# Four layers on graph pairs: the first x ahead of the loads, every queue in a new order, and fewer idle matmuls

## The chip, the cores and the metric

The kernel runs on all 8 cores of one Trainium2 chip (two dies of four cores). Each core works on its own 16 of 128 graphs and the cores don't exchange anything. The metric is the device time in microseconds (us) of the slowest core.

The engines are called by their names in the profile: PE is TensorE, PEld its weight loads, DVE is VectorE, ACT is ScalarE, POOL is GpSimd, SP is SyncE, which issues every DMA of this kernel.

## The reference

x is 128 graphs x 128 nodes x 256 features, adj is 128 x 128 x 128. Four layers follow each other, each with a LayerNorm and a ReLU ahead and a residual sum behind:

```python
h = relu(layernorm(x)); x = x + L0(h, adj)   # 3 hops: H += Xk @ Wk[k] + bk[k]; Xk = transition @ Xk
h = relu(layernorm(x)); x = x + L1(h, adj)   # graph attention: softmax over masked scores, elu
h = relu(layernorm(x)); x = x + L2(h, adj)   # three graph convolutions, adj @ (x @ W) + b
h = relu(layernorm(x)); x = x + L3(h, nodemask, adj, adj)  # 8-head attention, + 0.33 adj + 0.33 exp(-adj), @ W_out
```

In L0 the transition is `adj * exp(leaky_relu(sj + si + ab))`, divided by its row sums, where sj and si are two attention logits of `X @ Wv + bv`.

## The kernel before

**Tiling.** A core's 16 graphs are worked in 8 pairs (n = 1 to 8), 128 nodes on the 128 partitions, both graphs side by side. All the math is float32. The large weight products are done with three matmuls per product: the weight and the activation are each split into a high part (an ACT copy to a rounded type, "hi") and the rest (a subtraction, "lo"), and hi x lo, lo x hi and hi x hi are summed in PSUM.

**Stages of a pair.** L0: `f_stats0`, `f_apply0` (DVE norm), `f_transpose0` (PE), `f_h0` (ACT), `f_h0_lo` (DVE), `f_hop2_hi/lo`, `f_logits0`, `f_exp0` (ACT), `f_transition` (DVE), `f_trans_T`, `f_hop1`, `f_agg1`, `f_hop0`, `f_agg0`, `f_hops` and `f_x1` (DVE, giving x1). L1: `f_stats1` to `f_wh_hi/lo`, `f_logits1`, `f_maxima1`, `f_exp1` (ACT), `f_att1` (DVE), `f_attend1` (PE), `f_x2`. L2: `f_aggregate`, `f_first`, `s_support_a`, `s_second`, `s_support_b`, `s_third`. L3: `s_queries`, `s_keys`, `s_values`, `s_dots`, `s_exps`, `s_transpose_p`, `s_attend`, `s_project`, and `store`.

**Order.** Each engine has a hand-written list of calls (in the block of its name), which it executes strictly in that order; every step waits on semaphores for its inputs and for the buffers it overwrites. Pairs overlap, so the list of PE holds steps of up to four pairs in turn. The table `BANK` says which of the 8 PSUM banks each step's tile of each pair takes. In a PE call such as `f_hop2_hi(3, c0=1, x1=1)` the named arguments are steps that must have been done because they used that bank.

**Loads.** SP issues all DMAs from one list. `load_x(n)` for n > 3 waits for x1(n - 3), `load_adj(n)` for n > 2 for the transition of n - 2, `load_adj_t(n)` for n > 3 for three steps of n - 3. `load_masks` has two DMAs: the mask broadcast to all partitions (L298, 256 KB) and `mask_col_u8` (L299), one byte per element, 128 x 16 of them. Weights are loaded raw into areas that later hold activations (wq, wk, wv in `area_a`; wout in `area_c`); `high_part(w)` on ACT (its copy is L509) and `low_part(w)` on DVE (L1010) split them.

**Small products at the start.** `biases` (PE, six matmul instructions; DVE copies them) spreads three bias rows over the partitions, `attention0`, `attention_constant` and `attention1` (8, 4 and 8 matmuls of two columns) make the attention columns that are appended to k2 and w1. `keep_clock(count)` issues that many matmuls of 128 x 512 on zeros into a bank which nobody reads. PE's list begins:

```python
keep_clock(WARM_UP)            # 4
pe.wait_ge(sem["const_set"], 3)
biases()
keep_clock(8)
attention0()
f_transpose0(1)
attention_constant(bias_rows=1)
attention1()
f_hop2_hi(1, att0=1)
```

Of the kernel before, what the change touches and what calls it, by code (L numbers as in the profile page):

```python
# [4 lines left out]
def build(nc, x, adj, adj_t, nodemask, att_cols, l0_wv_t, l0_wk, l0_bk, l1_w, l1_w_t,  # L5
# [8 lines left out]
    GRAPHS, N, D = x.shape  # L14
# [23 lines left out]
    with ctx:  # L38
# [96 lines left out]
        def as_chunks(area, start, width):  # L135
# [23 lines left out]
            "TRANS_T": (7, 0, 7, 7, 3, 5, 5, 6),  # L159
# [26 lines left out]
            "warm": (6,),  # L186
# [74 lines left out]
        def _(sp):  # L261
# [44 lines left out]
            load_bias_rows()  # L306
# [7 lines left out]
            load_weight("k0")  # L314
            load_x(2)
            load_adj(1)
            load_adj_t(1)
            load_weight("g1")
            load_x(3)
# [12 lines left out]
            load_masks()  # L332
            load_x(5)
            load_adj(5)
            load_adj(6)
            load_x(6)
            load_adj(7)
            load_adj_t(4)
            load_x(7)
            load_adj(8)  # L340
            load_x(8)
            load_adj_t(5)
            store(1)
            load_adj_t(6)
            load_adj_t(7)
            store(2)
            store(3)
            load_adj_t(8)
# [8 lines left out]
        def _(gp):  # L357
# [1912 lines left out]
```

## Time and profile before

| | |
|---|---|
| median of 3 runs | 305.43 us (305.1 to 305.77) |
| the profiled execution | 306.96 us |
| its slowest core (core 1), first to last instruction | 305.0 us |
| the other cores | 301.3 to 303.7 us |
| PE busy | 296.2 us, 97% of the span |
| DVE, ACT, POOL busy | 237.9, 193.5, 88.2 us |
| chain that ended last | PE 87%, DMA 5%, DVE 4% |
| loaded and stored by DMA | 11.49 MB |

The page's busy times are of core 1. Its strip of 40 slices (7.6 us each) shows PE busy in tenths as `8898989999999999999999999999999999999995`, DVE as `1549999999997797799889745787897878547984` and the DMA engines as `4970652101120000010001000100010001010002`: the loads of the weights lie in the first five slices, the rest of the span has little DMA. Busy is no measure of speed: a matmul at half the clock is as busy as one at the full clock. Timeline rows are of one core and merge equal neighbours: start, duration from first start to last end, engine, line, operation, out<-in, shape, count, and in brackets the idle time before and who ended it.

### The profile page before, as it was taken

The numbers are of one execution on the slowest core, as the hardware profiler recorded it, in microseconds if no ns is written. First come the engines' busy times: TensorE is split into PE (matmuls) and PEld (weight loads), VectorE is DVE, ScalarE is ACT, GpSimd is POOL, SyncE is SP. The second block draws the span as 40 slices with busy tenths as digits, with TensorE's granted clock in tenths as the row PEclk, the third lists the DMA queues.
The fourth block names the chain that finished last, engine by engine and source line by source line (L and its number), as shares of the span: only waits on it lengthen the run. The fifth ranks groups of instructions, "written<-read, shape, count | busy, mean of one in ns | idle before, by whom it ended". The sixth has DMA issues, their size and how long they took to land.

```text
span 305.0 us, 7287 instructions; the slowest of 8 cores (301.3 to 305.0 us)
## 1 busy us (share of the span) xinstructions
PE 296.2 (97%) x2426; PEld 274.2 (90%) x2426; DVE 237.9 (78%) x889; ACT 193.5 (63%) x630; POOL 88.2 (29%) x114
## 2 busy tenths in 40 slices
PE   8898989999999999999999999999999999999995
PEld 3696979898999999999999999999999999999895
DVE  1549999999997797799889745787897878547984
ACT  2235777477885697568368676584685796428671
POOL 1101112214363181023603420244350535122021
PEclk9999999999999999999999999999999999999999
DMA  4970652101120000010001000100010001010002
GB/s 91 273 239 3 184 91 55 52 3 40 31 53 3 2 18 2 0 56 0 19 0 38 1 2 0 46 9 2 3 35 2 2 0 35 2 38 0 2 0 73
DMA packets 14895, 11.49 MB, mean 38 GB/s; under 512 B 2949, under 2 KB 13962, under 8 KB 14858
## 3 DMA queue, kind: packets, MB, share of 16 engines
q1 hardware_dynamic: 14858, 11.03, 13.2%
q8 instruction: 20, 0.33, 0.5%
q14 instruction: 17, 0.14, 0.2%
HBM read 8.93 MB, written 2.10 MB: 36 GB/s over the span
## 4 chain that ended last, share of the span: by engine, by line
PE 87%; DMA 5%; DVE 4%; ACT 1%; issue 1%; SPq 1%; POOL 0%; DVEq 0%; ACTq 0%
PE ps L1560 78%; PE ps L1863 5%; PE ps L1574 3%; DMA area_a<-l_wqkv 2%; DMA x<-x 2%; DVE stats L958 1%; DVE hn L971 1%; PE ps L1731 1%; PE ps L1670 0%; PE ps L1692 0%; ACT ps L550 0%; DVE h_lo L982 0%; POOL rstd L365 0%; ACT wv_hi L509 0%; DVE edge L1030 0%
## 5 line engine op out<-in xcount | busy, mean ns | idle before, releaser
L679 ACT ACTIVATE area_a<-ps,row_max 128x128 f32<-128x128 f32 x128 | 45.6, 393 | 14.7 <-DVE row_max L1158 14.6
L365 POOL TENSOR_TENSOR rstd<-veps,expo 128x2 f32<-128x2 f32 x32 | 24.4, 765 | 81.6 <-DVE veps L966 81.4
L1158 DVE CUSTOM_DVE_ANT_0 ps<-penalty,ps 128x128 f32<-128x128 f32 x128 | 32.7, 324 | 3.9 <-PE ps L1560 3.8
L679 ACT ACTIVATION_READ_ACCUMULATOR area_a<-ps,row_max 128x1 f32 x128 | 29.7, 232 | 0.0
L407 POOL TENSOR_TENSOR area_a<-area_a,inv_exps 128x512 f32<-128x512 f32 x16 | 17.4, 1090 | 40.2 <-DVE inv_exps L1164 39.9
L1560 PE MATMUL ps<-k_lo,h_hi 128*128 128x256 f32 (+1 forms) x96 | 27.9, 300 | 0.0
L1560 PE MATMUL ps<-k_hi,h_hi 128*128 128x256 f32 (+1 forms) x96 | 27.2, 292 | 0.0
L403 POOL TENSOR_TENSOR x_biased<-x,bias_rows 128x512 f32<-128x512 f32 x8 | 10.5, 1318 | 55.8 <-DVE x L1189 55.5
L958 DVE BATCH_NORM_STATS2 stats<-x 128x6 f32<-128x256 f32 x64 | 23.9, 414 | 2.8 <-DMA x<-x 2.6
L1560 PE MATMUL ps<-k_hi,h_lo 128*128 128x256 f32 (+1 forms) x96 | 25.2, 307 | 0.0
L1175 DVE TENSOR_TENSOR area_b<-ps,bias_T 128x512 f32<-128x512 f32 x32 | 21.2, 685 | 3.7 <-PE ps L1863 3.6
L982 DVE SCALAR_TENSOR_TENSOR h_lo<-ps,h_hi 128x512 fp32r<-128x512 f32 x24 | 16.5, 687 | 7.3 <-ACT h_hi L651 5.0
L1560 PEld LDWEIGHTS ps<-k_lo,h_hi 128*128 128x128 f32 x96 | 19.3, 201 | 0.2
L1122 DVE TENSOR_TENSOR y_lo<-y,y_hi 128x256 fp32r<-128x256 f32 x32 | 15.9, 534 | 4.5 <-ACT y L630 4.4
L971 DVE TENSOR_SCALAR hn<-x,mv,rstd 128x256 f32<-128x256 f32 x48 | 18.2, 426 | 1.3 <-POOL rstd L365 0.9
L1560 PEld LDWEIGHTS ps<-k_hi,h_hi 128*128 128x128 f32 x96 | 19.2, 200 | 0.1
L1863 PE MATMUL ps<-ident,area_a 128*128 128x128 f32 x128 | 18.2, 274 | 0.0
L1158 DVE DVE_READ_ACCUMULATOR2_ANT row_max<- 128x1 f32 x128 | 18.1, 141 | 0.0
L1560 PEld LDWEIGHTS ps<-k_hi,h_lo 128*128 128x128 f32 x96 | 17.6, 202 | 0.4 <-DVE zt_lo L1115 0.2
L1560 PE MATMUL ps<-g_lo,y_hi 128*128 128x256 f32 x64 | 16.7, 293 | 0.0
L1560 PE MATMUL ps<-area_c 64*128 64x128 f32 x256 | 16.4, 278 | 0.1
L1560 PE MATMUL ps<-wout_lo,ot_hi 128*128 128x256 f32 x64 | 16.5, 292 | 0.0
(168 smaller groups left out, 945.6 us busy)
## 6 DMA issues: line engine op xcount, KB each, us to landing
x<-x SPq DMA_DIRECT2D x8, 256.0 KB, 5.3
out_x<-x SPq DMA_DIRECT2D x8, 256.0 KB, 2.2
area_a<-l_wqkv SPq DMA_DIRECT2D x3, 512.0 KB, 8.8
adj_ij<-adj SPq DMA_DIRECT2D x8, 128.0 KB, 4.3
adj_ji<-adj_t SPq DMA_DIRECT2D x8, 128.0 KB, 3.0
area_b<-l_wk SPq DMA_DIRECT2D x3, 256.0 KB, 7.5
area_c<-l_w SPq DMA_DIRECT2D x2, 256.0 KB, 7.1
area_c<-l_wout SPq DMA_DIRECT2D x1, 512.0 KB, 7.2
```

What stands on the lines that cost most here:

```text
L365: gp.tensor_tensor(rstd[k][n % 2][:, :], veps[k][n % 2][:, :], expo[:, :], ALU.pow).then_inc(sem[f"rstd{k}"], 1)
L403: gp.tensor_tensor(x3_biased[:, :, :], x3[:, :, :], per_graph(bout_bc), ALU.add).then_inc(sem["x3_biased"], 1)
L407: gp.tensor_tensor(half(exps, q), half(exps, q), half(inv_exps, q).unsqueeze(2).broadcast_to([P, HALF, N]), ALU.mult)\
L679: e = act.activation(half(exps, q)[:, i, :], bank(f"dots{q}", n)[:, i * N:(i + 1) * N], ACT.Exp, bias=half(row_max, q)[:, i:i + 1], scale= ...
L958: b = dve.bn_stats(stats[k][s][:, g, :], src[:, g, :])
L971: dve.tensor_scalar(hn[k][:, g, :], src[:, g, :], mv[k][n % 2][:, g, 0:1], rstd[k][n % 2][:, g:g + 1], ALU.subtract, ALU.mult).then_inc(se ...
L982: dve.scalar_tensor_tensor(low[:, :, :, :].rearrange("p c g n -> p (c g n)"), full, 0.0, high[:, :, :, :].bitcast(fp32).rearrange("p c g n ...
L1122: dve.tensor_tensor(ys[layer][1][:, c, :], y_raw[layer][:, c, :], ys[layer][0][:, c, :].bitcast(fp32), ALU.subtract).then_inc(sem[f"y{laye ...
L1158: last = dve.tensor_tensor_reduce(out=scores, in0=penalty[n % 2][:, q // 2, :], in1=scores, scale=1.0, scalar=CAP, op0=ALU.add, op1=ALU.mi ...
L1175: dve.tensor_tensor(half(attn_T, q), bank(f"PROBS_T{q}", n).rearrange("p (h n) -> p h n", n=N), bias_T[n % 2][:, q // 2, :].unsqueeze(1).b ...
L1560: return pe.matmul(o, lhsT, rhs, start=start, stop=stop, skip_group_check=True)
L1863: last = pe.transpose(bank(f"PROBS_T{q}", n)[:, i * N:(i + 1) * N], half(exps, q)[:, i, :], ident[:, :])
```

## The change

The diff is an exchange of order. What it does:

- **SP.** The list began with the bias rows, columns, k1, x(1), Wv transposed, k2. It now begins with x(1), columns, Wv transposed, k2, x(2), k1, bias rows, k0. Further on, g3, the masks and wout now come ahead of wv, and all of them behind x(4). adj_t(2) is ahead of x(4).
- **PE.** Of the 16 idle matmuls 12 are gone (8 behind `biases`, 4 behind `f_hop0(1)`); the first four stay. `biases` goes behind `f_hop2_lo(1)`, `attention_constant` to the front, `attention1` behind `f_hop1(1)`, `f_transpose0(2)` ahead of `f_hop1(1)`. The rest of the list is exchanged here and there.
- **ACT, DVE, POOL.** The lists are reordered to fit. On ACT, `high_part("wv")` comes behind `f_exp0(3)`, `f_wh(1)`, `f_logits1(1)` and still ahead of `f_exp1(1)`; `high_part` of g3 and wout, and `low_part` of them on DVE, come some 10 to 20 us later. DVE's `biases` goes from the front to behind `f_apply0(2)`.
- **PSUM.** The `BANK` table is new in nearly every entry, and so are the named bank waits of PE. POOL's `masks(n)` waits for bias_T(n - 2) as well.

No step of the computation is added or removed.

```diff
 @@ SP's list
+            load_x(1)
             load_columns()
-            load_weight("k1")
-            load_x(1)
             load_wv_t()
             load_weight("k2")
+            load_x(2)
+            load_weight("k1")
+            load_bias_rows()
+            load_weight("k0")
             load_w1_t()
+            load_adj(1)
             load_weight("w1")
...
             load_adj(2)
-            load_weight("g2")
             load_weight("wq")
-            load_weight("g3")
             load_weight("wk")
+            load_adj_t(2)
             load_x(4)
             load_adj(3)
+            load_weight("g3")
+            load_masks()
+            load_weight("wout")
             load_weight("wv")
-            load_weight("wout")
-            load_adj_t(2)
+            load_x(5)
             load_adj_t(3)
             load_adj(4)
-            load_masks()
-            load_x(5)
 @@ POOL, masks(n)
                 for q in range(4):
                     again(gp, f"row_max{q}", n, 2)
+                again(gp, "bias_T", n, 2)
 @@ ACT's list
-            high_part("g3", D)
-            f_agg1(2)
             f_sup2(3)
             f_row_logit(3)
+            f_exp0(3)
+            f_wh(1)
+            f_logits1(1)
             high_part("wv", INNER)
-            f_exp_adj(1)
-            f_exp0(3)
-            f_logits1(1)
-            f_wh(1)
-            f_h0(4)
             f_exp1(1)
             f_trans_T(3)
+            f_h0(4)
             f_agg1(3)
 @@ DVE's list
+            f_stats0(1)
+            f_apply0(1)
+            attention_bias()
+            low_part("k2", D)
+            attention0_lo()
+            f_h0_lo(1)
+            f_stats0(2)
+            low_part("k1", D)
+            f_apply0(2)
             biases()
-            f_stats0(1)
-            low_part("k1", D)
-            f_apply0(1)
-            attention0_lo()
-            low_part("k2", D)
-            f_h0_lo(1)
-            attention_bias()
+            low_part("k0", D)
+            f_transition(1)
+            low_part("w1", D)
+            f_stats0(3)
+            f_h0_lo(2)
+            low_part("g1", D)
+            f_cap(1)
+            f_apply0(3)
             attention1_lo()
...
             f_maxima1(1)
             f_stats1(2)
+            f_att1(1)
+            low_part("wv", INNER)
+            f_apply1(2)
             f_h0_lo(4)
-            f_att1(1)
-            f_apply1(2)
-            low_part("wv", INNER)
             f_pos(1)
 @@ PE's list
             keep_clock(WARM_UP)
             pe.wait_ge(sem["const_set"], 3)
-            biases()
-            keep_clock(8)
+            attention_constant()
             attention0()
             f_transpose0(1)
-            attention_constant(bias_rows=1)
-            attention1()
-            f_hop2_hi(1, att0=1)
+            f_hop2_hi(1)
             f_hop2_lo(1)
-            f_hop1(1)
-            f_logits0(1, att1_cols=1)
+            biases(c0=1)
+            f_logits0(1)
+            f_transpose0(2, sup2=1)
+            f_hop1(1, h0_lo=1)
+            attention1(bias_rows=1)
+            f_trans_T(1)
             f_hop0(1, sup2=1)
-            keep_clock(4)
-            f_trans_T(1, h0_lo=1)
-            f_transpose0(2, bias_rows=1)
             f_agg1(1)
...
+            f_hop1(3, h1_lo=1)
             f_logits1(1, x1=2)
-            f_hop1(3, sup2=3)
+            f_transpose0(4, wh=1, wh_logits=1)
             f_trans_T(3, trans=3)
-            f_hop0(3, wh=1, wh_logits=1)
+            f_hop0(3, trans_T=2)
             f_agg1(3)
-            f_attend1(1, h0_lo=4)
+            f_attend1(1, sup2=3)
```

## Rows read from the trace of the kernel before

**Rows 1.** Spans of the cores (us from first to last instruction, mean granted clock).

```profile
core 1: 305.0 us, clock 0.998
core 2: 301.3 us, clock 0.994
```

**Rows 2.** Timeline of PE, `f_attend1(1)` on core 1 and on core 2.

```profile
45.53 1.10 PE L1560 MATMUL ps<-wh,edge 128*128 128x256 f32 x4 [0.66 <-DVE edge L1093]
...
41.27 1.10 PE L1560 MATMUL ps<-wh,edge 128*128 128x256 f32 x4 [0.66 <-DVE edge L1093]
```

**Rows 3.** Core 1: stretch, us, busy PE, PEld, DVE, ACT, POOL; clock, DMA share, GB/s.

```profile
100.00:150.00 50.00, 50.00 (x437) 47.95 (x436) 42.64 (x169) 34.44 (x129) 16.38 (x21) 1.00 0.04 12
```

**Rows 4.** Timeline of PE on core 1, 0 to 24 us.

```profile
1.30 1.89 PE L1560 MATMUL ps<-warm 128*128 128x512 bf16 x4 [1.30 <-POOL warm L410]
3.13 1.21 PE L1560 MATMUL ps<-bk_rows,ones 3*128 3x256 f32 x2
...
5.98 3.59 PE L1560 MATMUL ps<-warm 128*128 128x512 bf16 x8
10.38 1.87 PE L1560 MATMUL ps<-cols,x 128*128 128x2 f32 x8 [0.81 <-DMA x<-l_wv_t]
12.58 1.12 PE L1574 MATMUL ps<-ident,hn 128*128 128x128 f32 x4 [0.33 <-DVE hn L971]
...
15.91 0.56 PE L1560 MATMUL ps<-k_lo,h_hi 128*128 128x258 f32 x1
...
20.55 0.35 PE L1560 MATMUL ps<-k_hi,h_lo 128*128 128x256 f32 x1
...
20.98 0.38 PE L1670 MATMUL ps<-ident,sup 128*128 128x128 f32 x2
...
22.62 1.04 PE L1560 MATMUL ps<-warm 128*128 128x512 bf16 x4
24.06 0.41 PE L1692 MATMUL ps<-ident,edge 128*128 128x128 f32 x2 [0.41 <-DVE edge L1039]
```

**Rows 5.** Busy time by stretch on core 4 (columns as in rows 3).

```profile
12.00:15.00 3.00, 3.00 (x17) 3.00 (x16) 1.76 (x6) 1.81 (x4) 0.00 (x0) 0.52 0.83 216
```

**Rows 6.** Timeline of SP's DMA issues, core 1 (start, duration of the issue).

```profile
2.75 0.46 SPq L284 DMA_DIRECT2D x<-x  x1
...
29.66 0.37 SPq L284 DMA_DIRECT2D x<-x  x1
...
35.47 1.02 SPq L299 DMA_DIRECT2D mask_col_u<-nodemask  x1
40.10 3.18 SPq L284 DMA_DIRECT2D x<-x  x1
```

**Rows 7.** DMA issues: size, us to landing; core 1's x(1), wv, column mask, then core 6's mask.

```profile
x<-x SPq DMA_DIRECT2D x1, 256.0 KB, 6.9
...
area_a<-l_wqkv SPq DMA_DIRECT2D x1, 512.0 KB, 7.2
...
mask_col_u<-nodemask SPq DMA_DIRECT2D x1, 2.0 KB, 11.5
...
mask_col_u<-nodemask SPq DMA_DIRECT2D x1, 2.0 KB, 7.6
```

**Rows 8.** Timeline of DVE and ACT on core 1: x1(1), wv_hi, `f_exp1(1)`, `f_att1(1)`.

```profile
28.94 0.69 DVE L1052 SCALAR_TENSOR_TENSOR x<-ps,x 128x512 f32<-128x512 f32 x1
...
37.80 1.06 ACT L509 ACTIVATE wv_hi<-area_a 128x1024 fp32r<-128x1024 f32 x1 [0.59 <-DMA area_a<-l_wqkv]
...
42.53 0.40 ACT L588 ACTIVATE edge<-edge,neg_max 128x128 f32<-128x128 f32 x1
...
44.35 1.03 DVE L1093 TENSOR_SCALAR edge<-edge,inv_sum 128x128 f32<-128x128 f32 x2
```

**Rows 9.** Busy time by stretch on core 1 (columns as in rows 3).

```profile
42.00:43.00 1.00, 1.00 (x11) 1.00 (x10) 0.97 (x4) 0.92 (x4) 0.00 (x0) 1.00 0.24 7
46.00:47.00 1.00, 1.00 (x6) 0.87 (x6) 1.00 (x2) 0.34 (x1) 0.00 (x0) 1.00 0.93 249
```

More of the change, by code:

```diff
@@ L502, in _ @@
             probs(0, 8)
+            bias(8)
             probs(2, 8)
@@ L725, in _ @@
             f_elu(1)
-            high_part("wout", D)
+            f_h1(2)
             f_sup2(4)
-            f_h1(2)
+            f_exp_adj(1)
             f_row_logit(4)
@@ L732, in _ @@
             f_trans_T(4)
+            f_zt(1)
             f_wh(2)
-            f_zt(1)
+            f_agg1(4)
+            high_part("g3", D)
+            f_logits1(2)
             f_h1(3)
-            f_agg1(4)
-            f_logits1(2)
             f_h0(5)
@@ L741, in _ @@
             f_sup2(5)
+            f_exp1(2)
             f_row_logit(5)
+            f_exp0(5)
             s_sup_a(1)
-            f_exp0(5)
-            f_exp1(2)
-            f_h1(4)
+            high_part("wout", D)
             relu_hi(2, 1)
@@ L753, in _ @@
             s_sup_b(1)
+            f_trans_T(5)
             f_exp1(3)
-            f_trans_T(5)
             f_h0(6)
@@ L898, in _ @@
             f_logits1(8)
+            f_exp1(8)
             relu_hi(1, 7)
             relu(1, 7)
-            f_exp1(8)
             s_k_01(6)
@@ L1275, in _ @@
             s_stats3(1)
+            low_part("wout", D)
+            s_apply3(1)
             f_pos(3)
-            f_hops(5)
-            s_apply3(1)
             f_cap(4)
@@ L1335, in _ @@
             f_maxima1(5)
-            f_apply0(8)
+            f_att1(5)
             s_ot_lo(0, 1)
@@ L1425, in _ @@
             s_rsum(1, 4)
-            y_lo(2, 6)
             s_rsum(0, 4)
             s_probs(1, 4)
+            f_maxima1(7)
+            s_h3_lo(5)
+            y_lo(2, 6)
             f_hops(8)
             s_at(3, 4)
+            f_att1(7)
             s_rsum(2, 4)
@@ L1905, in _ @@
+            attention1(bias_rows=1)
+            f_trans_T(1)
             f_hop0(1, sup2=1)
-            keep_clock(4)
-            f_trans_T(1, h0_lo=1)
-            f_transpose0(2, bias_rows=1)
             f_agg1(1)
-            f_hop2_hi(2, sup2=1)
+            f_hop2_hi(2, trans=1, trans_T=1)
             f_agg0(1)
             f_hop2_lo(2)
-            f_logits0(2, h0_lo=2)
-            f_transpose0(3, trans_T=1)
-            f_hop0(2, sup2=2)
+            f_transpose0(3, h0_lo=2)
+            f_logits0(2, bias_rows=1)
@@ L1916, in _ @@
+            f_hop0(2, att1_cols=1)
             f_hop1(2, sup2=2)
-            f_transpose1(1, trans=1)
-            f_trans_T(2, trans=2)
-            f_hop2_hi(3, c0=1, x1=1)
+            f_trans_T(2, sup2=2)
+            f_hop2_hi(3, agg1=1, x1=1)
             f_agg1(2)
+            f_transpose1(1, att0=1)
             f_hop2_lo(3)
             f_agg0(2)
-            f_wh_hi(1, sup2=3, h1_lo=1)
-            f_transpose0(4, agg1=2)
-            f_logits0(3, h0_lo=3)
+            f_logits0(3, sup2=3)
@@ L1953, in _ @@
+            f_hop2_lo(5)
+            s_support_a_hi(1, x1=3)
+            f_wh_hi(3, y1=1, sup2=5)
+            f_logits0(5, sup2=5)
             f_wh_lo(3)
-            f_hop2_lo(5)
-            s_support_a_hi(1, h0_lo=5)
             s_support_a_lo(1)
-            f_logits0(5, y1=1)
-            f_hop1(5, x1=4)
-            s_second(1, sup2=5)
+            f_hop0(5, h1_lo=3)
+            s_second(1, masked1=2)
+            f_attend1(2, x1=4)
             f_transpose1(4, sup_a=1)
-            f_hop0(5, sup2=5)
@@ L1962, in _ @@
-            f_attend1(2, masked1=2)
-            s_support_b_hi(1, trans=5)
-            f_logits1(3, h1_lo=4)
-            f_transpose0(6, y2=1)
+            s_support_b_hi(1, h0_lo=5)
+            f_hop1(5, trans=5)
+            f_logits1(3, y2=1)
             s_support_b_lo(1)
             f_wh_hi(4, wh=3, wh_logits=3)
+            f_trans_T(5, h1_lo=4)
             f_wh_lo(4)
-            f_trans_T(5, x2=2)
-            s_third(1, masked1=3)
+            f_transpose0(6, x2=2)
             f_agg1(5)
-            f_attend1(3, sup_b=1)
+            s_third(1, trans_T=5)
@@ L1981, in _ @@
-            s_queries_hi(1, sup2=6, x2=3)
+            s_queries_hi(1, x3=1, x2=3)
             s_queries_lo(1)
-            f_first_hi(2, zt_lo=2)
+            f_first_hi(2, h3_lo=1)
             f_first_lo(2)
-            f_attend1(4, h3_lo=1)
-            s_values(0, 1, q=1, masked1=4)
+            f_attend1(4, zt_lo=2)
+            s_values(0, 1, q=1)
+            s_support_a_hi(2, trans=6)
+            f_trans_T(6, x1=5)
             s_values(1, 1)
-            f_aggregate(3, x1=5)
-            f_trans_T(6, trans=6)
@@ L1990, in _ @@
-            s_support_a_hi(2, q=1)
+            f_agg1(6)
+            f_aggregate(3, y1=2)
+            f_hop0(6, trans_T=6)
+            f_first_hi(3, masked1=4)
             s_support_a_lo(2)
-            f_first_hi(3, y1=2)
-            f_agg1(6)
-            f_hop0(6, zt_lo=3)
             f_first_lo(3)
-            s_second(2, v=1)
-            f_aggregate(4, sup_a=2)
-            s_keys(1, v=1, trans_T=6)
-            f_transpose1(5, agg1=6)
+            f_transpose1(5, zt_lo=3)
+            s_keys(1, v=1)
@@ L2085, in _ @@
[L2085 to L2088 removed]
+            s_transpose_p(2, 3, exps3=3)
+            f_first_hi(5, zt_lo=5)
+            f_transpose0(8, x3=4)
+            f_first_lo(5)
+            f_wh_hi(7, attn_T2=3, exps1=3)
+            f_wh_lo(7)
+            f_aggregate(6, x4_1=2)
+            s_transpose_p(1, 3, v=3)
+            s_support_a_hi(5, v=3)
+            s_transpose_p(3, 3, exps0=3)
@@ L2107, in _ @@
+            s_support_a_lo(6)
+            s_keys(4, ot1_lo=3, y2=5)
+            s_third(5, trans=8)
+            f_trans_T(8, q=4)
+            s_dots(0, 4, q=4, sup_a=6, ot0_lo=3, k_01=4, k_23=4)
             s_dots(1, 4)
```

823 lines of the change are left out of this document (400 added, 423 removed), and 44 rows, old and new, of the table BANK.

## The prediction

> **What bounds the kernel now.** I read the cores' spans first, then where TensorE (PE) stops having holes, then the chain before that point, and last the DMA queue. Core 1 is the slowest [rows 1]. The first attention product of layer 1, `f_attend1(1)`, starts at 45.53 us on core 1 and at 41.27 us on core 2 [rows 2]. Subtract these from the spans: 305.0 - 45.53 = 259.5 us and 301.3 - 41.27 = 260.0 us. On the other six cores the difference lies between the same bounds, give or take 0.3 us. After that product PE is simply full: 50.00 of 50.00 us in 100 to 150 [rows 3]. So the rest of the kernel is a block of 259.5 us that slides with the start of `f_attend1(1)`, and a change to the first 45 us is worth what it moves this start, almost one to one. A change of order in the block has little to win, since nothing there is idle.
>
> The first 45 us are another kernel. PE does 12 idle matmuls in holes (8 at 5.98 us, 4 at 22.62 us) and runs slowly for long: the same four idle matmuls take 1.89 us at 1.30 us and 1.04 us at 22.62 us, which are the levels of 1.2 and 2.4 GHz; a single product still takes long at 15.91 us and the change comes at 20.55 us [rows 4]. Where a record exists, the granted clock says the same: core 4 has 0.52 in 12 to 15 us, after it had risen earlier and PE then did short work with holes [rows 5]. (Core 1's record begins only with its rise, so its earlier 1.00 is no measurement.)
>
> **The change, early part.** SyncE's queue begins with three bias rows, columns, k1 and only then x(1), whose issue is at 2.75 us [rows 6] and which lands 6.9 us later, at 9.65 us [rows 7]. Now x(1) is first, at about 0.7 us, and the transposed Wv is the second large load, issued at about 1.6 us. I let it take what x(1) took in that place, 6.9 us: it lands at 8.5 us instead of 10.38 us, when `attention0` starts [rows 4]. The eight idle matmuls (3.59 us) vanish into a wait and cost nothing by themselves: that wait is for DMA.
>
> PE now does `attention_constant` and `attention0` before `f_transpose0(1)`. They took 0.85 us (8 small ones in the second take 1.87 us [rows 4], the first has 4) and 1.87 us: 8.5 + 2.7 = 11.2 us against 12.58 us for the transposes. Behind these stood `attention_constant` and `attention1`, until the hop product at 15.91 us: 3.3 us after the transposes' start. Now only the copy to h0_hi is waited for; 1.1 us of transposes and 0.7 us of copy give 13.0 us, 2.9 us earlier. From there to `f_logits0(1)` stood 24 products, 15.91 to 20.98 us, 5.1 us. Now there are 12 at the lower level (2.6 us) and `biases`, which took 3.13 to 5.98 us = 2.85 us there [rows 4]: 5.4 us. `f_logits0(1)` comes at 18.4 us, 2.6 us earlier. The three bias loads are now behind five large ones; issued at about 4 us they need to land by 15.6 us, and x(1), in the same stretch, took 6.9 us. If they came late, PE's queue would stand at `biases`, and DVE's `biases`, k0_lo and the first transition with it. Hop products, `attention1` and the next transposes now lie in the hole that held the last four idle matmuls (3.1 us from 20.98 to 24.06 us); about 3.1 us of work at 2.4 GHz goes there, so without those four nothing is lost if the clock has risen by then. In this trace the rise comes 4.6 us after the first hop product; from 13.0 us that is about 17.6 us. If it comes 2 us later, `f_trans_T(1)` is about 1 us later; I keep that as a bound.
>
> VectorE (DVE) is the bound from here to 45 us. Between `f_logits0(1)` and the first x1 it gets w1_lo, the cap and a small part before the hop sum and loses one normalisation: +0.5 us. x1(1), at 28.94 + 0.69 = 29.6 us [rows 8], comes **2.1 us earlier**, at 27.5 us (bounds 1 to 3.5 us). Without anything else the DVE then reaches `f_att1(1)` 0.6 us sooner still, since g3_lo is moved behind it: -2.8 us altogether.
>
> **The change, SyncE's queue behind x(4).** load_x(4) waits for x1(1) and is issued at 29.66 us [rows 6]. In the kernel before, adj(3) and then wv follow it, and wv lands 7.2 us after its issue [rows 7], at 37.8 us, where wv_hi starts on ScalarE (ACT) [rows 8]: 8.1 us after x1(1). In the changed kernel x(4) is followed by adj(3), g3, **both mask loads, wout, and only then wv**. The second mask load moves 2 KB and lands 11.5 us after its issue at 35.47 us [rows 6, 7], at 47.0 us. While it runs, the rest of the queue stands: in 42 to 43 us the engines move 7 GB/s at a DMA share of 0.24, and 249 GB/s return in 46 to 47 us [rows 9]. The next load, x(5), needs 3.18 us for its issue alone [rows 6]. Today nothing urgent is behind it. In the new order wv is; x(5), adj_t(3) and adj(4) come behind wv and are wanted later still.
>
> Count from x1(1). Four issues of about 0.5 us put the column mask at +1.9 us. With 0.9 MB ahead at the 250 GB/s of [rows 9] its own packets begin at about +5.5 us. In the old trace the queue ahead of it was empty about 4 us after its issue (an estimate, by 1 MB left at that rate), so they last 11.5 - 4 = 7.5 us, of which I take 7: done at +12.5 us. wout and wv are 1 MB, 4 us: wv lands at **+16.5 us** (bounds: +12.6 us with the 7.6 us landing of core 6 [rows 7], +18.6 us if all is simply added to the 8.1 us: 7 us and 3.5 us).
>
> ACT has wv_hi ahead of `f_exp1(1)`, `f_trans_T(3)`, `f_h0(4)` and `f_agg1(3)`; behind these wait `f_att1(1)` on DVE, and `f_agg1(3)` and `f_attend1(1)` on PE. After wv's landing come wv_hi 0.96 us, the exponentials 0.9 us, DVE's reciprocal and scaling 1.2 us [rows 8]: 3.1 us, so `f_attend1(1)` stands at +19.6 us. Today it is at 45.53 - 29.63 = +15.9 us. That is **3.7 us later**, against 2.1 us earlier for x1(1): 1.6 us later in all. PE has by then done the same set of products as in the old kernel when `f_attend1(1)` starts (wh(1), all three hops of pair 3, the transposes of pair 4), so nothing is made up.
>
> **The clock again.** PE runs out of work after `f_hop0(3)`, about 13.4 us after x1(1), and can go on 2.1 us after wv's landing, at +18.6 us: 5 us idle. The old kernel never leaves it idle for over 1 us in this stretch. Core 4 shows a fall after a stretch of short work [rows 5]. When it falls here, PE resumes at 1.2 GHz; the old trace needs 4.6 to 4.8 us of dense products (15.91 to 20.55 us) for the rise, and a share of 1 - 1.04 / 1.89 = 0.45 of that is lost: 2.1 us. Bounds 0 and 2.1 us; I take 2.1 us, as the hole is longer than any in [rows 4].
> The Trainium skill, "TensorE: Matmul & The Clock Gate", section "HAM oscillation", has a kernel whose TensorE is throttled at each DMA wait and starts again cold; by that rule the fall is certain, and it changes the sum by nothing beyond the 2.1 us already taken. It speaks against a wait of this kind, and core 4's row agrees.
>
> **The sum.** -2.1 (early part) + 3.7 (wv) + 2.1 (clock) = +3.7 us. The profiled execution took 306.96 us with a span of 305.0 us, 1.5 us above the median of 305.43 us. On the median: **309.1 us**. Bounds with the wait there: 305.43 - 3.5 - 0.2 = 301.7 us and 305.43 - 1 + 5.8 + 2.1 = 312.3 us. All other moves (banks, order in the full block, wout_lo and g3_lo later on DVE, one more POOL wait on bias_T) I cost at nothing: full PE hides them; without that cover, the two parts are 1.8 us of DVE.
>
> **Rivals.**
> 1. *wv does not wait for the masks.* Then all that stands is the early gain: 305.43 - 2.8 = 302.6 us (301.5 to 304). For it: completion need not follow the queue, and on core 6 the column mask is done after 7.6 us [rows 7]; then wv would be at +12.6 us and hardly late: 303.3 us. Against it: the 7 GB/s of [rows 9] with x(5) in issue. The Trainium skill, "DMA: Bandwidth & Descriptors", section "Queues, rings and completion order", says that completion is not first in, first out per issuing engine; taken for itself that is this rival. The same section has each engine take its descriptors in ring order, which the trace bears out more. Chance 0.36.
> 2. *wv is late but the clock stays.* 305.43 + 1.6 = 307.0 us. It decides from the length of the hole; chance 0.17.
> 3. *The early gain is lost since PE starts cold.* The rise comes after `f_trans_T(1)` and nothing of 2.1 us is left, while wv is on time: about 305.4 us. Against it: dense work begins earlier than before. Chance 0.05.
>
> My forecast has 0.42. **Chances:** faster by over 0.2% (about what a measurement of this kernel can tell from no change) 0.36, within 0.2% 0.05, slower 0.59. The range holds rival 1's centre and most of the forecast's spread: 302.4 to 311.0 us. Slower cases alone: 306.5 to 311.0 us.
>
> **What would show it.** x1(1) near 27.5 us on the slowest core; in SyncE's rows a long issue of wout right behind the column mask; ACT's wv_hi waiting several us for l_wqkv, starting at 43 to 45 us; a PE hole of about 5 us ahead of `f_agg1(3)`, then a granted clock of 0.5 for some us; span minus start of `f_attend1(1)` 259.5 us, plus about 2 us of clock. If wv_hi starts by 40 us, the forecast is wrong and rival 1 right. If the difference is not near 259.5 us on cores whose clock stayed, the full block was not as neutral as I hold it.

## The result and the profile after

| | before | after |
|---|---|---|
| median, us (range, runs) | 305.36 (305.1 to 305.77, 4) | **315.83** (313.44 to 316.65, 4) |
| ratio | | 1.0329, 95% interval 1.0271 to 1.0387 |
| the profiled execution, us | 306.96 | 315.48 |
| span of its slowest core, us | 305.0 (core 1) | 313.7 (core 3) |

The change costs 10.5 us. The forecast was 309.1 us: slower, as it came, and in part by the chain that was named, but by far too little. 315.83 us lies outside the range of 302.4 to 311.0 us.

From the page of the changed kernel (core 3): busy time, the strips of PE and its clock, and the shares of the chain that ended last.

```profile
PE 296.2 (94%) x2414; PEld 275.7 (88%) x2414; DVE 237.1 (76%) x889; ACT 192.9 (61%) x630; POOL 89.3 (28%) x114
...
PE   3999946999999999999999999999999999999996
...
PEclk9999996999999999999999999999999999999999
...
PE 79%; DVE 7%; DMA 5%; ACT 3%; SPq 3%; issue 2%; DVEq 0%; ACTq 0%
```

PE is busy for the same 296.2 us as before, although 12 idle matmuls (3.59 + 1.04 = 4.6 us in [rows 4]) are gone. What is new are the 4 and the 6 in its strip (39 to 55 us), and a clock of 0.6 in the second of these slices. SP's queue now has 3% of the chain.

Spans and clocks of three cores (the answer to [rows 1]):

```profile
core 3: 313.7 us, clock 0.989
...
core 6: 307.9 us, clock 1.000
core 7: 300.9 us, clock 1.000
```

Eight cores ran one program, and they differ by 12.8 us. Two things set where a core lies: when its clock first rose, and how long it waited for wv.

Timeline of PE on core 3, 0 to 54 us (the answer to [rows 2] and [rows 4]):

```profile
6.84 0.99 PE L1561 MATMUL ps<-cols 128*128 128x2 f32 x4 [3.65 <-DMA x<-l_wv_t]
...
9.40 1.09 PE L1575 MATMUL ps<-ident,hn 128*128 128x128 f32 x4
11.27 0.55 PE L1561 MATMUL ps<-k_lo,h_hi 128*128 128x258 f32 x1 [0.78 <-ACT h_hi L529]
...
14.12 1.22 PE L1561 MATMUL ps<-bk_rows,ones 3*128 3x256 f32 x2
15.14 1.91 PE L1561 MATMUL ps<-x,ones 1*128 1x256 f32 x4
16.98 0.69 PE L1671 MATMUL ps<-ident,sup 128*128 128x128 f32 x2
...
22.44 0.67 PE L1693 MATMUL ps<-ident,edge 128*128 128x128 f32 x2
...
24.82 0.41 PE L1561 MATMUL ps<-k_hi,h_lo 128*128 128x256 f32 x1
...
25.25 0.31 PE L1561 MATMUL ps<-k_hi,h_hi 128*128 128x256 f32 x1
...
49.40 2.08 PE L1561 MATMUL ps<-sup,trans_T 128*128 128x256 f32 x4 [6.14 <-ACT trans_T L510]
51.27 1.68 PE L1561 MATMUL ps<-wh,edge 128*128 128x256 f32 x4
```

The first transposes stand at 9.40 us (12.58 us before) and `f_logits0(1)` at 16.98 us (20.98 us). Then the lead melts: the first `f_trans_T` is at 22.44 us, and PE stays at the lower level until a product of 128x256 goes from 0.41 to 0.31 us at 25.25 us. Before `f_agg1(3)` PE is idle for 6.14 us, and `f_attend1(1)` starts at 51.27 us.

On core 7 the same six bias matmuls take 0.80 and 1.02 us instead of 1.22 and 1.91 us, so its clock rose there (first two rows); its `f_logits0(1)` and first `f_trans_T` follow:

```profile
13.72 0.80 PE L1561 MATMUL ps<-bk_rows,ones 3*128 3x256 f32 x2
14.36 1.02 PE L1561 MATMUL ps<-x,ones 1*128 1x256 f32 x4
15.31 0.43 PE L1671 MATMUL ps<-ident,sup 128*128 128x128 f32 x2
...
18.44 0.44 PE L1693 MATMUL ps<-ident,edge 128*128 128x128 f32 x2
```

The other cores tell the same by the length of single products (0.41 or 0.42 us at the lower level, 0.28 us at the upper). In the kernel before, the rise comes 2.9 to 4.9 us after the first hop product on all eight cores. In the changed kernel it comes 3 us after it on core 7, 9 us after on cores 0, 2 and 5, and 14 to 15 us after on cores 1, 3, 4 and 6.

SP's issues on core 3 (the answer to [rows 6]), from adj(3), right behind x(4) at 29.80 us, to x(5):

```profile
30.21 0.47 SPq L288 DMA_DIRECT2D adj_ij<-adj  x1
30.72 0.47 SPq L266 DMA_DIRECT2D hn<-l_w  x1
31.23 0.47 SPq L298 DMA_DIRECT2D mask_u<-nodemask  x1
31.74 0.43 SPq L299 DMA_DIRECT2D mask_col_u<-nodemask  x1
32.22 5.57 SPq L266 DMA_DIRECT2D area_c<-l_wout  x1
37.83 1.65 SPq L266 DMA_DIRECT2D area_a<-l_wqkv  x1
39.97 0.37 SPq L284 DMA_DIRECT2D x<-x  x1
```

Their times to landing, and the packets from 29 to 41 us (the answer to [rows 7]):

```profile
DMA packets 3138, 1.11 MB, mean 93 GB/s; under 512 B 2060, under 2 KB 3009, under 8 KB 3137
...
area_c<-l_wout SPq DMA_DIRECT2D x1, 512.0 KB, 13.7
area_a<-l_wqkv SPq DMA_DIRECT2D x1, 512.0 KB, 9.4
...
mask_col_u<-nodemask SPq DMA_DIRECT2D x1, 2.0 KB, 10.7
```

Two thirds of the packets, 2060, are under 512 B; the column mask has 128 x 16 = 2048 elements of one byte. It lands at 31.74 + 10.7 = 42.4 us, wout, issued behind it, at 45.9 us, and wv at 47.2 us.

On every core wv lands after the column mask. The mask takes 9.0 to 10.7 us on cores 0 to 4 and 8.4, 7.4 and 5.9 us on cores 5, 6 and 7.

DVE and ACT on core 3 (the answer to [rows 8]): x1(1), wv_hi, `trans_T(3)`.

```profile
29.09 0.69 DVE L1053 SCALAR_TENSOR_TENSOR x<-ps,x 128x512 f32<-128x512 f32 x1
...
47.26 1.06 ACT L510 ACTIVATE wv_hi<-area_a 128x1024 fp32r<-128x1024 f32 x1 [6.10 <-DMA area_a<-l_wqkv]
48.99 0.36 ACT L510 ACTIVATE trans_T<-ps 128x256 f32<-128x256 f32 x1
```

Stretches of core 3 (columns as in rows 3; the answer to [rows 9]):

```profile
37.00:38.00 1.00, 1.00 (x8) 0.95 (x9) 1.00 (x3) 0.74 (x3) 0.91 (x1) 1.00 0.21 0
...
45.00:48.00 3.00, 0.00 (x0) 0.00 (x0) 0.00 (x0) 0.74 (x1) 0.00 (x0) 0.63 0.40 132
48.00:51.00 3.00, 1.60 (x4) 1.33 (x5) 1.85 (x5) 1.83 (x7) 0.00 (x0) 0.50 0.01 3
51.00:54.00 3.00, 3.00 (x17) 2.62 (x16) 1.56 (x4) 1.57 (x3) 0.00 (x0) 0.74 0.03 5
54.00:57.00 3.00, 3.00 (x24) 2.76 (x23) 2.78 (x10) 2.00 (x6) 0.00 (x0) 1.00 0.00 0
```

While the column mask runs, 0 GB/s flow at a DMA share of 0.21 (37 to 38 us). PE is empty in 45 to 48 us, the granted clock falls within that hole, is 0.50 after it and 1.00 again from 54 us. On core 5 the clock falls behind a hole of 2.25 us (0.42 us for one product); on core 6 it stays at 1.00 behind one of 1.42 us. Core 5:

```profile
43.12 1.15 PE L1561 MATMUL ps<-sup,trans_T 128*128 128x256 f32 x4 [2.25 <-ACT trans_T L510]
...
46.21 0.42 PE L1561 MATMUL ps<-k_lo,h_hi 128*128 128x258 f32 x1
```

For every core I took the end of x1(1), the start of wv_hi and that of `f_attend1(1)`, both counted from x1(1), and the block (span minus start of `f_attend1(1)`):

| | x1(1), us | wv_hi at x1(1) + | `f_attend1(1)` at x1(1) + | block, us |
|---|---|---|---|---|
| before, 8 cores | 25.4 to 29.6 | 7.4 to 9.2 | 15.9 (two cores 16.1 and 16.8) | 259.3 to 260.0 |
| after, core 3 | 29.8 | 17.5 | 21.5 | 262.4 |
| after, cores 0, 1, 2, 4 | 27.9 to 30.1 | 15.2 to 17.3 | 19.2 to 21.3 | 262.6 to 264.4 |
| after, core 5 | 27.4 | 13.6 | 16.7 | 263.2 |
| after, core 6 | 30.3 | 12.8 | 15.9 | 261.7 |
| after, core 7 (wv_hi doesn't wait) | 24.5 | 11.3 | 14.6 | 261.8 |

### The profile page after: what moved, and what is told of

Its sections match the earlier page's. It is cut to its first block, busy times and chain, and to the rows that moved or that the text cites. A ratio compares the mean times of both kernels' runs of the same rounds, so it can differ in the third digit from the quotient of the medians.

```text
span 313.7 us, 7259 instructions; the slowest of 8 cores (300.9 to 313.7 us)
## 1 busy us (share of the span) xinstructions
PE 296.2 (94%) x2414; PEld 275.7 (88%) x2414; DVE 237.1 (76%) x889; ACT 192.9 (61%) x630; POOL 89.3 (28%) x114
## 3 DMA queue, kind: packets, MB, share of 16 engines
q1 hardware_dynamic: 14858, 11.03, 12.3%
## 4 chain that ended last, share of the span: by engine, by line
PE 79%; DVE 7%; DMA 5%; ACT 3%; SPq 3%; issue 2%; DVEq 0%; ACTq 0%
PE ps L1561 71%; PE ps L1864 4%; PE ps L1575 3%; DMA area_a<-l_wqkv 3%; SPq L266 2%; ACT area_a L680 2%; DMA x<-l_wv_t 2%; DVE stats L959 1%; DVE hn L972 1%; DVE x L1053 1%; DVE ps L1048 1%; DVE h_lo L983 0%; PE ps L1671 0%; PE ps L1693 0%; DVE mv L964 0%
## 5 line engine op out<-in xcount | busy, mean ns | idle before, releaser
L365 POOL TENSOR_TENSOR rstd<-veps,expo 128x2 f32<-128x2 f32 x32 | 25.6, 803 | 127.1 <-DVE veps L967 126.8
L680 ACT ACTIVATION_READ_ACCUMULATOR area_a<-ps,row_max 128x1 f32 x128 | 31.1, 243 | 0.0
L408 POOL TENSOR_TENSOR area_a<-area_a,inv_exps 128x512 f32<-128x512 f32 x16 | 17.6, 1102 | 35.2 <-DVE inv_exps L1165 35.2
L1561 PE MATMUL ps<-k_hi,h_lo 128*128 128x256 f32 (+1 forms) x96 | 26.3, 315 | 0.0
L972 DVE TENSOR_SCALAR hn<-x,mv,rstd 128x256 f32<-128x256 f32 x48 | 19.8, 458 | 5.1 <-POOL rstd L365 4.8
L1561 PEld LDWEIGHTS ps<-k_hi,h_hi 128*128 128x128 f32 x96 | 19.9, 207 | 0.1
L1561 PE MATMUL ps<-wout_lo,ot_hi 128*128 128x256 f32 x64 | 16.7, 295 | 0.0
L1575 PE MATMUL ps<-ident,hn 128*128 128x128 f32 x96 | 15.8, 287 | 0.9 <-DVE hn L972 0.9
L1561 PEld LDWEIGHTS ps<-area_c 64*128 64x128 f32 x256 | 15.0, 188 | 1.6 <-issue 1.4
## 6 DMA issues: line engine op xcount, KB each, us to landing
area_c<-l_wout SPq DMA_DIRECT2D x1, 512.0 KB, 13.7
```

The lines of the kernel that those rows point to most:

```text
L365: gp.tensor_tensor(rstd[k][n % 2][:, :], veps[k][n % 2][:, :], expo[:, :], ALU.pow).then_inc(sem[f"rstd{k}"], 1)
L408: gp.tensor_tensor(half(exps, q), half(exps, q), half(inv_exps, q).unsqueeze(2).broadcast_to([P, HALF, N]), ALU.mult)\
L680: e = act.activation(half(exps, q)[:, i, :], bank(f"dots{q}", n)[:, i * N:(i + 1) * N], ACT.Exp, bias=half(row_max, q)[:, i:i + 1], scale= ...
L972: dve.tensor_scalar(hn[k][:, g, :], src[:, g, :], mv[k][n % 2][:, g, 0:1], rstd[k][n % 2][:, g:g + 1], ALU.subtract, ALU.mult).then_inc(se ...
L1561: return pe.matmul(o, lhsT, rhs, start=start, stop=stop, skip_group_check=True)
L1575: last = pe.transpose(o[:, at:at + N], hn[k][:, g, c * P:(c + 1) * P], ident[:, :])
```

## The experiments

In "measured", a ratio is that to the kernel before, run on the same chip, with its 95% interval. Unless a diff says otherwise, the kernel is the changed one.

**wv back in front.**

```diff
             load_adj(3)
+            load_weight("wv")
             load_weight("g3")
-            load_masks()
             load_weight("wout")
-            load_weight("wv")
+            load_masks()
             load_x(5)
```

> The changed kernel with wv right behind adj(3) on SyncE's queue, and g3, wout and both masks behind it; nothing else differs. Theory (wv waits for the column mask, ScalarE stands, TensorE runs empty and its clock falls): wv_hi starts about 8 us after x1(1) as in the old kernel, no TensorE hole over 1 us, no fall, f_attend1(1) 15 to 16 us after x1(1) instead of 21.5; the slowest core about 307 us in span, a median near 308.5 us. Rival (the loss is mostly the cold start and the new order of the full block): the hole goes but the median stays above 312 us.

Measured: 308.85 us against 306.18, ratio 1.009 (1.0063 to 1.0116). On all eight cores wv_hi runs without a wait, 11.3 us after x1(1) in ACT's own order, `f_attend1(1)` is at +14.6 us, and the mean clock is 0.999 or 1.000. So the late wv costs 1.0329 - 1.009 = 2.4% of the time, 7 us, the fall of the clock included. What is left is still 0.9% slower than before: the block is 261.6 to 261.8 us, and x1(1) comes at 25.0 to 30.4 us, on the slowest cores no earlier than before. That is not the 302.6 us which I gave for wv on time.

**Only the column mask behind wv.**

```diff
             load_weight("g3")
-            load_masks()
+            load_mask_rows()
             load_weight("wout")
             load_weight("wv")
+            load_mask_columns()
             load_x(5)
```

> The changed kernel with only the second mask load (one byte per element, 2 KB) moved behind wv; mask rows (256 KB), g3 and wout stay ahead of wv. Theory (the column mask alone is the plug): wv lands 11 to 13 us after x1(1) instead of 17.5, f_attend1(1) 15 to 16.5 us after it, no fall of the clock; median 308 to 310 us. Rival (bytes ahead or the broadcast of the mask rows delay wv): wv still lands 15 us or more after x1(1), median above 312 us.

Measured: 309.51 us against 306.18, 1.0093 (1.0061 to 1.0125). With g3, the 256 KB of the row mask and wout still ahead, wv_hi waits 1.9 us at most and starts at +11.3 to +13.3 us, and no clock falls. The 2 KB of the column mask are the plug, the rest of the queue ahead of wv is nearly free.

**The old kernel with the masks ahead of wv.**

```diff
             load_adj(3)
+            load_masks()
             load_weight("wv")
...
             load_adj(4)
-            load_masks()
             load_x(5)
```

> The old kernel with one difference: both mask loads are issued between adj(3) and wv. Theory: wv lands some 15 to 16 us after x1(1) instead of 8.1, TensorE has a hole of 4 to 6 us and its clock falls; f_attend1(1) 3.5 to 5 us later, and 2 us for the clock: median 310 to 313 us. Rival (masks cost little where the rest of the order isn't changed): within 1 us of 305.4 us.

Measured: 313.57 us against 306.18, 1.0244 (1.0226 to 1.0261). This edit alone costs the old kernel 2.4%; `f_attend1(1)` comes 5 to 9 us later after x1(1), more than the 3.5 to 5 us expected. Core 2, on ACT, then PE, then SP:

```profile
43.30 1.06 ACT L509 ACTIVATE wv_hi<-area_a 128x1024 fp32r<-128x1024 f32 x1 [8.32 <-DMA area_a<-l_wqkv]
...
47.25 0.66 PE L1692 MATMUL ps<-ident,edge 128*128 128x128 f32 x2 [7.29 <-DVE edge L1039]
...
30.70 4.20 SPq L266 DMA_DIRECT2D area_a<-l_wqkv  x1
```

wv's issue, right behind the mask, takes 4.20 us. ACT waits 8.32 us and PE 7.29 us, longer than in the changed kernel although wv lands earlier after x1(1) (+13.1 to +15.9 us): in the old order of ACT `f_exp0(3)` stands behind wv_hi, so `f_trans_T(3)` and, behind it on PE, `f_hop0(3)` wait as well. On core 2 `f_attend1(1)` starts 8.7 us behind wv_hi, on core 3 of the changed kernel 4.0 us: the new order of ACT makes such a wait cheaper. The block stays at 259.2 to 260.2 us, the old value, so the larger block of the changed kernel belongs to its other orders and not to a wait.

**Twenty idle matmuls in the place of the hole.** `keep_clock` takes the bank to write as a second argument here.

```diff
             f_hop0(3, trans_T=2)
+            keep_clock(20, ps[:, 0, :])
             f_agg1(3)
```

> The changed kernel with 20 idle matmuls of 512 columns on zeros (4.3 us at 2.4 GHz) between f_hop0(3) and f_agg1(3), where TensorE waits for ScalarE; wv is as late as before. Theory (the fall of the clock has a price of its own, about 2 to 3 us on the cores with the long hole): those cores keep 2.4 GHz, the median falls to 312.5 to 313.8 us. Rival (the wait for wv is the whole loss and the fall costs nothing): 315.8 us, or more where the idle matmuls outlast the wait.

Measured: 312.96 us against 306.18, 1.0219 (1.0192 to 1.0246). No clock falls (0.998 to 1.000) and the block is 261.6 to 261.8 us on all cores, the value without a fall. The edit has a cost of its own: seven cores have `f_attend1(1)` at +18.5 us however early wv was (wv_hi at +11.8 to +15.2 us), so there PE was held by the idle matmuls. On core 1 wv was the last to come (wv_hi at +16.2 us) and `f_attend1(1)` follows 3.1 us behind its start. In the changed kernel, on the cores whose clock fell most, it follows 4.0 us behind. A fall is thus worth 0.9 us there and 262.4 - 261.7 = 0.7 us (core 3) to 264.4 - 261.7 = 2.7 us (core 0) in the block: 1.6 to 3.6 us.

**The cold start: eight idle matmuls, then twelve, with wv early.** Both have the first edit, and:

```diff
             pe.wait_ge(sem["const_set"], 3)
+            keep_clock(8)
             attention_constant()
             attention0()
             f_transpose0(1)
+            keep_clock(4)
             f_hop2_hi(1)
```

The first of the two has only the `keep_clock(8)`, the second both.

> The changed kernel with wv right behind adj(3) and, besides, 8 idle matmuls behind the first four, where TensorE waits for the transposed Wv. Theory (a cold TensorE costs the early gain: x1(1) falls at 25, 27.5 or 30.4 us on the cores by when the clock rises): the rise comes earlier on most cores, no core has x1(1) at 30 us, and the slowest core has it at 28 us or before; median 305.5 to 307 us. Rival (the idle matmuls only fill a wait and their activity is forgotten by the first hop product): the same spread up to 30.4 us, median 308.9 us.

Measured: 307.7 us against 305.62, 1.007 (1.0052 to 1.0088), slower than expected. x1(1) comes at 22.7 to 26.3 us on seven cores and at 30.08 us on core 0, which alone sets the time. Its first hop product:

```profile
11.05 0.55 PE L1561 MATMUL ps<-k_lo,h_hi 128*128 128x258 f32 x1 [0.78 <-ACT h_hi L529]
```

and its stretches (columns as in rows 3):

```profile
9.00:12.00 3.00, 2.22 (x11) 1.85 (x11) 1.83 (x5) 1.64 (x4) 0.00 (x0) 0.52 0.98 282
...
21.00:24.00 3.00, 3.00 (x16) 3.00 (x16) 1.35 (x7) 0.97 (x3) 0.69 (x1) 0.50 0.00 0
```

Its clock had risen (four two-column matmuls take 0.61 us, on core 3 of the changed kernel 0.99 us) and fell again around the small products and the 0.78 us hole ahead of the first hop, and PE, full, was still at 0.50 in 21 to 24 us.

> The changed kernel with wv right behind adj(3), 8 idle matmuls ahead of attention_constant and 4 more between f_transpose0(1) and f_hop2_hi(1), where TensorE waits 0.8 us for h0_hi. With the first 8 alone seven of eight cores had x1(1) at 26.3 us or before, one at 30.1 us. Theory (the short products and the wait ahead of the first hop product let the clock fall again or hold it low; filling them ends that): no core over 28 us, median 305 to 306.5 us. Rival (the late core has another cause, and the 4 add 0.9 to 1.7 us of their own): one or more cores near 30 us, median 307.7 us or more.

Measured: **303.47 us against 305.59, 0.9922 (0.989 to 0.9953)**: faster than both kernels, and than the 305 to 306.5 us expected. Every core has x1(1) by 21.2 to 23.8 us, `f_attend1(1)` at +14.6 us, and a block of 261.6 to 263.1 us. Core 3:

```profile
8.99 1.34 PE L1561 MATMUL ps<-warm 128*128 128x512 bf16 x4
17.72 0.44 PE L1693 MATMUL ps<-ident,edge 128*128 128x128 f32 x2
```

and two stretches of it:

```profile
9.00:12.00 3.00, 3.00 (x14) 2.00 (x12) 2.48 (x10) 1.59 (x4) 0.00 (x0) 0.59 1.05 290
...
15.00:18.00 3.00, 2.96 (x28) 2.88 (x27) 2.90 (x12) 1.99 (x5) 0.00 (x0) 1.00 1.01 288
```

The four in the first row fill the wait of the first hop for h0_hi, and `f_trans_T(1)` comes at 17.72 instead of 22.44 us. The idle matmuls don't hold the clock: on five of the eight cores it is 0.50 to 0.67 in 9 to 12 us. But it is back within some 3 us of the first hop product on all eight, and 1.00 in 15 to 40 us.

**The twelve idle matmuls alone**, in the changed kernel with its late wv (the same edit of PE, SP's list left as it is).

> The changed kernel with its loads as they are (wv behind the masks), and only the idle matmuls of the last version added: 8 ahead of attention_constant, 4 between f_transpose0(1) and f_hop2_hi(1). Theory (two separate losses that add up): x1(1) at 22 to 24.5 us on all cores as with wv early, the wait for wv still there with f_attend1(1) 19 to 22 us after x1(1); of 315.8 us the 5.4 us of the cold start go: 309.5 to 311.5 us. Rival (the two losses cover each other, since an earlier x1(1) only waits longer for wv): above 313 us.

Measured: 310.23 us against 306.2, 1.0134 (1.0069 to 1.0199). x1(1) comes at 22.1 to 23.7 us on seven cores and at 26.0 us on core 4, not below 24.5 us on all as expected. With this the four corners are there:

| ratio to before | 4 idle matmuls | 16 |
|---|---|---|
| wv behind the masks | 1.0329 | 1.0134 |
| wv ahead of them | 1.009 | 0.9922 |

wv is worth 2.4% and 2.1%, the idle matmuls 2.0% and 1.7%: about 7 and 5.5 us, and within the intervals they add up.

**The old kernel without its twelve idle matmuls, and without the eight.**

```diff
             biases()
-            keep_clock(8)
             attention0()
...
             f_hop0(1, sup2=1)
-            keep_clock(4)
             f_trans_T(1, h0_lo=1)
```

> The old kernel without its 12 idle matmuls in the early holes (8 behind biases, 4 behind f_hop0(1)); the first four stay, and all the rest as it was. Theory (the idle matmuls buy an earlier rise of the clock): the late cores get x1(1) 1 to 3 us later than now (29.6 us at the latest), the median rises to 306.5 to 308 us. Rival (they are neutral): within 0.6 us of the kernel before.

> The old kernel without the 8 idle matmuls behind biases; the four behind f_hop0(1) stay. Theory: nearly all of what the twelve are worth is in these 8, which lie ahead of the first hop product: the same as without all 12 (306.5 to 308 us). Rival (the four in the hole behind f_hop0(1) hold the clock, or none matter): within 0.6 us of the kernel before.

Measured: 306.63 us, 1.0026 (1.0 to 1.0053), without the twelve and 306.21 us, 1.0021 (1.0007 to 1.0034), without the eight, both against 305.62. In the old order they give some 0.6 to 1 us, in the new one 5.5. Without the twelve that is the low end of what was expected, without the eight it is the rival (within 0.6 us). x1(1) is at 26.8 to 29.0 and 26.4 to 29.3 us: no core of the profiled executions has it at 30. Without the twelve the clock rises 3 to 6 us after the first hop product on all eight cores, against up to 15 us in the changed kernel. So it isn't the loss of the idle matmuls in itself that costs 5 us, but that loss with the new order of the start.

**x(1) first, in the old kernel.**

```diff
+            load_x(1)
             load_bias_rows()
             load_columns()
-            load_weight("k1")
-            load_x(1)
             load_wv_t()
+            load_weight("k1")
             load_weight("k2")
```

> The old kernel with only the head of SyncE's queue in another order: x(1), bias rows, columns, transposed Wv, k1, k2. Theory (the earlier x(1) and Wv are worth what they move the first transposes): transposes at 9.5 to 10.5 us instead of 10.4 to 12.6, x1(1) 1 to 2 us earlier, median 304 to 304.8 us. Rival (the clock's rise, not the loads, sets x1(1)): within 0.6 us of the kernel before.

Measured: 306.7 us against 305.62, 1.0036 (1.0022 to 1.0049): neither the gain nor the rival's 0.6 us, but 1.1 us slower. Timeline of PE on core 1:

```profile
4.66 1.19 PE L1560 MATMUL ps<-bk_rows,ones 3*128 3x256 f32 x2 [1.47 <-DMA x<-l_bout]
...
7.49 3.59 PE L1560 MATMUL ps<-warm 128*128 128x512 bf16 x8
10.88 1.70 PE L1560 MATMUL ps<-cols,x 128*128 128x2 f32 x8
12.44 1.09 PE L1574 MATMUL ps<-ident,hn 128*128 128x128 f32 x4
```

`biases` is now late (4.66 against 3.13 us), the eight idle matmuls slide behind it, and `attention0` starts at 10.88 us instead of 10.38. x1(1) is at 24.7 to 29.1 us (25.4 to 29.6 before). An early x(1) is worth nothing here as long as PE's list has `biases` and idle matmuls ahead of it; why the median is 1.1 us higher is open.

**Why `f_attend1(1)` stands at +14.6 us when wv is on time.** The old kernel has +15.9 us. I moved DVE's g3_lo behind `f_stats1(4)`, as the change does, and in a second kernel also wv_hi and `f_exp_adj(1)` on ACT:

```diff
             f_h1_lo(1)
-            low_part("g3", D)
             f_apply0(4)
...
             f_stats1(4)
+            low_part("g3", D)
...
             f_row_logit(3)
-            high_part("wv", INNER)
-            f_exp_adj(1)
             f_exp0(3)
...
             f_trans_T(3)
+            high_part("wv", INNER)
+            f_exp_adj(1)
             f_agg1(3)
```

> The old kernel with one DVE step moved: low_part of g3 (0.6 us) from behind f_h1_lo(1) to behind f_stats1(4). Theory (VectorE sets the start of f_attend1(1) in the old kernel): it comes up to 0.6 us earlier after x1(1) than 15.9 us; median 304.8 to 305.3 us. Rival (ScalarE behind wv sets it): still 15.9 us after x1(1), median 305.6 us.

> The old kernel with low_part of g3 late, as in the run before, and ScalarE's high_part of wv and f_exp_adj(1) moved behind f_trans_T(3), so that nothing on the way to f_attend1(1) waits for wv. Theory: f_attend1(1) at 14.6 to 15.2 us after x1(1) as in the changed kernel with wv early, while the full block keeps its 259.5 us: 0.7 to 1.3 us faster than the old kernel, median 304.3 to 304.9 us, faster than both kernels. Rival (low_part of wv on VectorE then waits and delays the block): no gain, 305.6 us or more.

Measured: 306.09 us, 1.001 (0.9994 to 1.0025), and 305.36 us, 0.9981 (0.9956 to 1.0006), both against 305.59. `f_attend1(1)` stays at +15.9 us with the first and comes to +15.3 us with the second. The 0.6 us that I gave g3_lo isn't there; it came only with ACT's order, and the interval of that kernel's ratio still holds 1. Where the other 0.7 us come from is open.

## Why the prediction was right and wrong

On the slowest cores (core 1 before, core 3 after) the span grew by 313.7 - 305.0 = 8.7 us:

| step | forecast | core 3 |
|---|---|---|
| x1(1) | -2.1 | +0.15 |
| wv_hi late: wv_hi + 3.1 us against 15.9 us | +3.7 | 17.5 + 3.1 - 15.9 = +4.7 |
| the clock falls in the hole | +2.1 | 0.9 + 0.7 = +1.6 |
| the block | 0 | 261.7 - 259.5 = +2.2 |
| sum | +3.7 | +8.65 |

The median moved by 10.5 us, 1.8 us more than these spans: the profiled execution of the kernel before was 1.6 us above its median, with x1(1) of core 1 at 29.6 us, 1.4 us later than on any other core. So against a median execution the early part probably lost more than the 0.15 us of the table.

**Right: the plug.** The column mask was to be done at x1(1) + 12.5 us and was at +12.7 us. The issue right behind it blocks SP (5.57 us), wout and wv then took 4.8 us where I had 4, so wv came at +17.5 and not at +16.5 us. The 3.1 us behind it held on cores 5 and 6, whose clock hadn't fallen by then, though [rows 8] has 1.06 us for wv_hi and not 0.96 us. The first three experiments show that it is this 2 KB load, in either kernel. The Trainium skill, "DMA: Bandwidth & Descriptors", section "Rules for kernel authors", says that a non-contiguous last dimension is lowered to one descriptor per element, and to rearrange; the 2060 small packets for 2048 elements agree. Rival 1 had wv pass the mask, or a short mask. The first happened on no core. The second did: on core 7 the mask landed after 5.9 us (10.7 us on core 3), and wv_hi didn't wait at all. But the slowest core sets the time, and it would not have given 302.6 us either (308.85 with wv on time).

**Right: the fall of the clock.** A hole of 6.1 us (5 us forecast) brought it down on core 3, 2.25 us did on core 5, and 1.4 us didn't on core 6. It was back 3.5 us after PE resumed on core 3 (49.40 us, and 0.28 us for a product at 52.91 us) where I had 4.6 to 4.8 us, and its price lies at 1.6 to 3.6 us by core. Rival 2 is out.

**Wrong: the early part, by 2.2 us here.** Up to `f_logits0(1)` the gain was larger than forecast (16.98 against 18.4 us), since the first loads land sooner: wv_t's issue at 1.72 us, first product at 6.84 us. The step that failed is "in this trace the rise comes 4.6 us after the first hop product; from 13.0 us that is about 17.6 us". On core 3 it came 14 us after, at 25.25 us, on core 7 some 3 us after, and on no other core sooner than 8.7 us. From `f_logits0(1)` to x1(1) core 7 needs 9.2 us, which is what I had (18.4 to 27.5 us), and core 3 12.8 us. The 3.6 us are the price of the lower level behind `f_logits0(1)`. I carried over a delay from one order of work to another: before, 24 dense products followed each other with `attention1` ahead; now 12 are followed by six bias matmuls with contraction over one or three rows. That it is these which delay the rise is not shown; no run moved them alone. I bounded a late rise at 1 us, in `f_trans_T(1)` alone, and made its full form a rival of 5 in 100 that excludes the late wv. It came in addition. The added idle matmuls (1.7 to 2.0%) show its price over all cores: 5.5 us. On core 3 against core 7 it is 4.9 us from the first hop product to x1(1) (18.5 against 13.7 us): the 3.6 us, and 1.3 us for the work ahead of `f_logits0(1)`, which I had at the lower level too.

**Wrong: the block is not neutral, by 2.2 us.** "Full PE hides them" was argued from a busy share of 50.00 in 50 us. In all kernels with the new orders the block is 261.6 us or more without a fall, with the old ones 259.2 to 260.2 us. On core 1 PE is idle for 3.2 us of the block before and for 4.7 us with wv early, and busy 0.9 us longer. Of the added idle time 0.9 us are two waits for DVE's `hn`. One of them (PE, DVE, POOL):

```profile
151.25 0.67 PE L1575 MATMUL ps<-ident,hn 128*128 128x128 f32 x4 [0.54 <-DVE hn L972]
...
148.73 2.05 DVE L1094 TENSOR_SCALAR edge<-edge,inv_sum 128x128 f32<-128x128 f32 x2
...
148.72 1.28 POOL L398 TENSOR_TENSOR x_biased<-x,bias_rows 128x512 f32<-128x512 f32 x1
```

The other seven such pairs of this core take 0.48 or 0.49 us. This one takes 2.05 us and starts together with a POOL operation of 1.28 us. The 1.03 us of [rows 8] are no undisturbed pair either: there a POOL operation of 0.72 us starts 0.03 us behind it. The Trainium skill, "SBUF — State Buffer", section "Who interferes with whom", says that VectorE in its two-port modes, which a `tensor_scalar` can enter, and GpSimd lock each other out of a shared pair of ports, whoever issues first. These rows look like it, but no run here tried it. Which moves of the diff make the 2.2 us stays open.

## What to carry to other kernels

A load of few bytes can be the longest in a queue: look at its time to landing and at the issue behind it, and keep it away from anything that a queue's order puts in front of urgent weights. The delay until the clock rises belongs to the order of work in which it was measured, and in one order it can differ by 11 us between cores; when small matmuls come between the dense ones, idle matmuls in the waits are worth a try (5.5 us gained here, under 1 us in the old order) and their effect must be judged on the latest of the cores. Before calling the rest of a kernel neutral, see whether its order changed too, and take span minus a landmark on every core as the measure.

## What was not expected of the hardware

- 2 KB in 2048 elements of one byte took 10.7 us to land on core 3 and let 0 GB/s through beside them (37 to 38 us, DMA share 0.21), but 5.9 us on core 7, where the load came 5.2 us before that of core 3; in the kernel before, the same load took 7.6 to 12.3 us. What makes one longer than the other wasn't tried.
- The granted clock of two cores with the same program rose some 11 us apart (about 14 and 25.25 us); PE of the later one, core 3, had no wait at all from 11.27 us until then.
- A hole of 2.25 us in PE's work was followed by a fall of the clock on core 5; after one of 1.92 us, on core 5 with the column mask behind wv, it stayed at 1.00.
- With x(1) and Wv transposed in front, the first product on them stood at 6.84 us, 5.1 us after the issue at 1.72 us; a load in that place took 6.9 us before [rows 7].
- Two DVE instructions that take 0.48 us elsewhere on the core took 2.05 us where they started together with a POOL operation of 1.28 us.
